# First layer of a four-layer graph network: z split into fp16 halves as rows, two crossbar transposes a tile in place of TensorE's

**Profiler page.** One profiled execution on the slowest core, in us unless ns is written; L12 is line 12 of the kernel. 1 busy time (PEld: TensorE's weight loads), 2 busy tenths in 40 slices (PEclk: granted clock), 3 DMA queues, 4 the chain that ended last, 5 costly groups with the idle time before them and its releaser, 6 DMA issues.

```text
span 2224.1 us, 36511 instructions
## 1 busy us (share of the span) xinstructions
PE 2187.8 (98%) x13793; PEld 1409.1 (63%) x13793; DVE 1461.2 (66%) x3322; ACT 931.2 (42%) x1289; POOL 857.0 (39%) x1067
## 2 busy tenths in 40 slices
PE   8999999999999999999999999999999999999997
PEld 4666666666666666666666666666666666666664
DVE  7888643433777765334699999765566667886563
ACT  4343343433445444333454544443334333343432
POOL 2111167513333331144455454443344412345462
PEclk9999999999999999999999999999999999999998
DMA  4534557553555554433656566676766747775562
GB/s 159 171 114 122 169 115 161 127 171 129 199 185 180 185 198 147 166 121 125 226 172 225 181 199 203 209 249 239 261 232 229 250 160 256 245 236 192 178 204 83
DMA packets 125860, 409.94 MB, mean 184 GB/s; under 512 B 22019, under 2 KB 22217, under 8 KB 125430
## 3 DMA queue, kind: packets, MB, share of 16 engines
q1 hardware_dynamic: 85318, 235.02, 31.5%
q0 software_dynamic: 40368, 172.60, 24.9%
HBM read 234.94 MB, written 179.89 MB: 187 GB/s over the span
## 4 chain that ended last, share of the span: by engine, by line
PE 89%; DVE 6%; issue 2%; ACT 1%; DMA 1%; POOL 1%; POOLq 0%; ACTq 0%; DVEq 0%; SPq 0%
PE ps_h L914 76%; PE ps_z L897 8%; PE ps_e L989 1%; PE ps_e L990 1%; DVE edge_mem L1155 1%; PE ps_e L979 1%; PE ps_e L980 1%; DVE bn L1073 1%; DVE z_lo L1125 1%; DMA rows<-row_out 1%; DMA row_in<-in_x 0%; ACT z L817 0%; DVE res L1144 0%; DVE res L1134 0%; ACT z_hi L809 0%
## 5 line engine op out<-in xcount | busy, mean ns | idle before, releaser
L914 PE MATMUL ps_h<-w_hi,z_hi 128*128 128x384 f16 x3792 | 926.8, 326 | 1.5 <-DVE w_lo L1064 1.5
L914 PE MATMUL ps_h<-w_lo,z_hi 128*128 128x384 f16 x3792 | 926.9, 326 | 0.0
L914 PE MATMUL ps_h<-w_hi,z_lo 128*128 128x384 f16 x3792 | 926.6, 326 | 0.0
L1125 DVE TENSOR_TENSOR z_lo<-ps_z,z_hi 128x768 f16<-128x768 f32 x316 | 301.6, 954 | 508.5 <-ACT z_hi L809 508.0
L914 PEld LDWEIGHTS ps_h<-w_lo,z_hi 128*128 128x128 f16 x3792 | 371.2, 98 | 245.7 <-issue 0.7
L914 PEld LDWEIGHTS ps_h<-w_hi,z_lo 128*128 128x128 f16 x3792 | 371.2, 98 | 245.6 <-issue 0.5
L914 PEld LDWEIGHTS ps_h<-w_hi,z_hi 128*128 128x128 f16 x3792 | 370.9, 98 | 223.3 <-issue 20.3
L804 ACT ACTIVATE row_out<-ps_h,grow 128x768 f32<-128x768 f32 x237 | 213.1, 899 | 646.8 <-PE ps_h L914 637.3
L897 PE MATMUL ps_z<-ident,z 128*128 128x128 f32 x1896 | 260.6, 274 | 1.5 <-DVE z_lo L1125 0.9
L809 ACT ACTIVATE z_hi<-ps_z 128x768 f16<-128x768 f32 x316 | 253.7, 803 | 1.7 <-PE ps_z L897 1.7
L897 PEld LDWEIGHTS ps_z<-ident,z 128*128 128x128 f32 x1896 | 224.9, 142 | 26.4 <-ACT z L817 3.4
(11 more groups left out here) (214 smaller groups left out, 2021.8 us busy)
## 6 DMA issues: line engine op xcount, KB each, us to landing
rows<-row_out SPq DMA_DIRECT2D x199, 384.0 KB, 3.9
row_in<-in_x SPq DMA_DIRECT2D x78, 384.0 KB, 3.6
rows<-e_out SPq DMA_DIRECT2D x60, 384.0 KB, 4.5
row_in<-rows SPq DMA_DIRECT2D x40, 384.0 KB, 4.4
x_rows<-pre SPq DMA_DIRECT2D x40, 384.0 KB, 3.2
res<-x_rows SPq DMA_DIRECT2D x40, 384.0 KB, 4.2
pure_rows<-row_out SPq DMA_DIRECT2D x39, 384.0 KB, 4.4
row_in<-pure_rows SPq DMA_DIRECT2D x39, 384.0 KB, 4.8
```

What stands on the lines that cost most here:

```text
L914: last = nc.tensor.matmul(ps_h[s][:, a, 0:HALF], zp[s][:, c, :], wp[:, c, a * HALF:(a + 1) * HALF], start=(c == 0 and zp is z_hi and wp is ...
L1125: V.tensor_tensor(pair3(z_lo[t.slot]), psum_pair(ps_z), pair3(z_hi[t.slot]), ALU.subtract).then_inc(z_lo_ready, 1)
```

**Starting point.**

| what | us |
|---|---|
| median of 3 runs | 2226.82 |
| lowest, highest | 2225.89, 2227.23 |
| the profiled execution's own time | 2225.99 |
| its span, from the first to the last instruction | 2224.1 |

**Task.**

```
h = relu(layernorm(x));  x1 = x + GAT(relu(GAT(h)))      # layers 1 and 2: h @ W, attention over edges
h = relu(layernorm(x1)); out = x1 + GCN(relu(GCN(h)))    # layers 3 and 4: h @ W, sum over edges
# x: 10000 x 768 float32; W: 768 x 768; 2500 edges (src, dst) plus one self-loop a node
```

**Patch.** Tiles 6 to 78 of layer 1 (`t.crossed`, 73 tiles) no longer go through `turn`, `upper_parts` and `low_parts`. ACT writes z as float32 rows (`make_z`) and at once a second time as fp16 rows (`make_half`), into the first half of a `res` buffer. DVE subtracts the two and writes the remainder as fp16 rows into the second half (`low_rows`). SP issues one crossbar transpose for each half, SBUF to SBUF, into a `x1_keep` buffer, in the form that the products take as weights (`cross_half`, `cross_rest`). `products` waits for both and reads them there.

Each step comes a window earlier: ACT's for tile w + 3 instead of w + 2, statistics for tile w + 4 instead of w + 3, x is loaded for tile w + 6 instead of w + 4, into four buffers (`row_in` and `row_x`) instead of two. `cross_half` stands in SP's window w for tile w + 3, `cross_rest` for tile w + 2. The 20 rank columns come 3 in 5 windows instead of 2 in 3, so that the last is in window 33 instead of 30 and all that follows is three windows later. The weights of layers 2 and 3 are loaded one sixth at a time in windows of their own, the masks in four parts. TensorE's `all_max` of layer 3 waits for `perm_ready`, and `statistics` for the `mean_var` of the tile two back.

```diff
         self.of = self.then = None
+        self.crossed = layer == 1 and g >= FIRST_CROSSED          # 6
-    rank_at = {2 + (3 * c) // 2: c for c in range(EC)}
+    rank_at = {2 + (5 * c) // 3: c for c in range(EC)}
+        z_cross = [b[:, :].bitcast(F16).rearrange("p (c q) -> p c q", q=P) for b in x1_keep]
+        z_half = [b[:, 0:D].bitcast(F16) for b in res]
+        x_rows_in = row_in + row_x
@@ SP @@
+            def cross_half(t):
+                s = t.xn % KEEP
+                sp.wait_ge(half_ready, t.xn + 1)
+                if t.xn >= KEEP:
+                    sp.wait_ge(h_ready, t.g - KEEP + 1)
+                sp.dma_start_transpose(z_cross[s][:, 0:KC, :], z_half[t.xn % 3][:, 0:D]).then_inc(half_crossed[s], 16)
+
+            def cross_rest(t):
+                s = t.xn % KEEP
+                sp.wait_ge(rest_ready, t.xn + 1)
+                sp.dma_start_transpose(z_cross[s][:, KC:2 * KC, :], z_half[t.xn % 3][:, D:2 * D]).then_inc(rest_crossed[s], 16)
@@ SP, window(w) @@
                 t = tile(w, 4)
-                if t and t.loaded and not t.by_pool:
+                if t and t.loaded and not t.by_pool and not t.crossed:
                     (load_x if t.layer == 1 else load)(t)
+                t = tile(w, 6)
+                if t and t.crossed:
+                    load_x(t)
                 t = tile(w, -1)
                 if t and t.stored:
                     store(t)
+                t = tile(w, 2)
+                if t and t.crossed:
+                    cross_rest(t)
+                t = tile(w, 3)
+                if t and t.crossed:
+                    cross_half(t)
@@ SP, the loop over windows @@
-                if w == 8:
-                    load_w(2)
+                if w >= 9 and w % 2 == 1 and w < 9 + 2 * KC:
+                    load_w(2, (w - 9) // 2)
-                if w == COUNTED + 3:
-                    load_masks()
+                if COUNTED + 3 <= w < COUNTED + 7:
+                    load_masks(w - COUNTED - 3)
-                if w == MASKS + 8:
-                    load_w(3)
+                if MASKS + 6 <= w < MASKS + 6 + KC:
+                    load_w(3, w - MASKS - 6)
@@ ACT @@
+            def make_half(t):
+                if t.xn >= 3:
+                    ago = t.xn - 3
+                    act.wait_ge(half_crossed[ago % KEEP], (ago // KEEP + 1) * 16)
+                nc.scalar.activation(z_half[t.xn % 3][:, 0:D], input_of(t)[:, :], ACT.Relu, bias=nmr[t.slot4][:, 0:1],
+                                     scale=rstd[t.slot4][:, 0:1]).then_inc(half_ready, 1)
-                if t := tile(w, 1):
+                t = tile(w, 1)
+                if t and not t.crossed:
                     upper_parts(t)
+                t = tile(w, 3)
+                if t and t.crossed:
+                    make_z(t)
+                    make_half(t)
@@ TensorE @@
+                if t.crossed:
+                    k = t.xn % KEEP
+                    pe.wait_ge(half_crossed[k], (t.xn // KEEP + 1) * 16)
+                    pe.wait_ge(rest_crossed[k], (t.xn // KEEP + 1) * 16)
+                    zh, zl = z_cross[k][:, 0:KC, :], z_cross[k][:, KC:2 * KC, :]
-                if t := tile(w, 1):
+                t = tile(w, 1)
+                if t and not t.crossed:
                     turn(t)
@@ DVE @@
+            def low_rows(t):
+                half = z_half[t.xn % 3]
+                dve.wait_ge(half_ready, t.xn + 1)
+                if t.xn >= 3:
+                    ago = t.xn - 3
+                    dve.wait_ge(rest_crossed[ago % KEEP], (ago // KEEP + 1) * 16)
+                V.tensor_tensor(half[:, D:2 * D], z[t.slot][:, :], half[:, 0:D], ALU.subtract).then_inc(rest_ready, 1)
```

More of the change, by code:

```diff
@@ L131, in number_tiles @@
             n["k"] += 1
-        if t.loaded:
+        if t.crossed:
+            t.xn = next_of("crossed") - 1
+        else:
+            t.tn = next_of("turned") - 1
+        if t.layer == 1:
+            t.in_slot, t.in_count = t.g % 4, t.g // 4 + 1
+        elif t.loaded:
             t.li = n["li"]
@@ L381, in build @@
         in_used = sem("in_used")
+        x_loaded = [sem(f"x_loaded{s}") for s in range(4)]
+        half_ready = sem("half_ready")
+        rest_ready = sem("rest_ready")
+        half_crossed = [sem(f"half_crossed{s}") for s in range(KEEP)]
+        rest_crossed = [sem(f"rest_crossed{s}") for s in range(KEEP)]
         x_ready = [sem(f"x_ready{s}") for s in range(2)]
@@ L479, in rows_free, with x_read, z_free, load_w @@
                 if ago.layer == 1:
-                    e.wait_ge(z_ready, ago.g + 1)
+                    x_read(e, ago)
                 else:
                     e.wait_ge(in_used, ago.k + 1)
+        def x_read(e, t):
+            if t.crossed:
+                e.wait_ge(half_ready, t.xn + 1)
+            else:
+                e.wait_ge(z_ready, t.g + 1)
+        def z_free(e, t):
+            if t.g >= 2:
+                ago = T[t.g - 2]
+                if ago.crossed:
+                    e.wait_ge(rest_ready, ago.xn + 1)
+                else:
+                    e.wait_ge(z_turned, ago.tn + 1)
         @block.sync
         def _(sp):
-            def load_w(layer):
-                if layer > 1:
+            def load_w(layer, c):
+                if layer > 1 and c == 0:
                     sp.wait_ge(w_ready, (layer - 1) * KC)
-                for c in range(KC):
-                    sp.dma_start(w_part(c), weight[layer][c * P:(c + 1) * P, :]).then_inc(w_loaded[c], 16)
+                sp.dma_start(w_part(c), weight[layer][c * P:(c + 1) * P, :]).then_inc(w_loaded[c], 16)
             def row_of(v):
@@ L591, in _ @@
                 if w == -2:
[L592 removed]
+                    for c in range(KC):
+                        load_w(1, c)
                     load_graph()
[L594 to L595 removed]
+                if w >= 9 and w % 2 == 1 and w < 9 + 2 * KC:
+                    load_w(2, (w - 9) // 2)
                 if w == COUNTED + 1:
                     store_dst()
[L598 to L599 removed]
+                if COUNTED + 3 <= w < COUNTED + 7:
+                    load_masks(w - COUNTED - 3)
                 if w == TURNED + 2:
@@ L611, in _ @@
                 if w == begin["2"] + 56:
-                    load_w(4)
+                    for c in range(KC):
+                        load_w(4, c)
                 window(w)
@@ L731, in window @@
                 t = tile(w, 3)
-                if t and t.layer in (1, 3):
+                if t and t.layer in (1, 3) and not t.crossed:
+                    norm_factors(t)
+                t = tile(w, 4)
+                if t and t.crossed:
                     norm_factors(t)
@@ L832, in window @@
                     evict(t)
-                if t := tile(w, 1):
+                t = tile(w, 1)
+                if t and not t.crossed:
                     upper_parts(t)
-                if t := tile(w, 2):
+                t = tile(w, 2)
+                if t and not t.crossed:
                     make_z(t)
+                t = tile(w, 3)
+                if t and t.crossed:
+                    make_z(t)
+                    make_half(t)
                 if gat and first and now is not None:
@@ L994, in all_max @@
                 pe.wait_ge(w_max, layer)
+                if layer == 3:
+                    pe.wait_ge(perm_ready, 1)
                 nc.tensor.matmul(w_max_ps, ones[:, :], w_diag, start=True, stop=True, skip_group_check=True).then_inc(w_max_all, 1)
@@ L1067, in loaded @@
             def loaded(t):
-                dve.wait_ge((pool_loaded if t.by_pool else sp_loaded)[t.in_slot], t.in_count * 16)
+                dve.wait_ge((x_loaded if t.layer == 1 else pool_loaded if t.by_pool else sp_loaded)[t.in_slot], t.in_count * 16)
             def statistics(t, rows):
                 s = t.slot
+                wait(dve, mean_var, t.ln - 1)
                 for a in range(2):
@@ L1386, in window @@
                     result(t)
-                if t := tile(w, 1):
+                t = tile(w, 1)
+                if t and not t.crossed:
                     low_parts(t)
+                t = tile(w, 2)
+                if t and t.crossed:
+                    low_rows(t)
                 if w == -1:
@@ L1403, in window @@
                         edge_max(layer, now)
-                if t := tile(w, 3):
+                t = tile(w, 3)
+                if t and not t.crossed:
                     (prepare_first if t.layer == 1 else prepare_third if t.layer == 3 else prepare_even)(t)
+                t = tile(w, 4)
+                if t and t.crossed:
+                    prepare_first(t)
                 if w in rank_at:
```

43 lines of the change are left out of this document (25 added, 18 removed).

**Predicted.** TensorE was taken to bound layer 1. From the profiled 2225.99 us, 48.2 for 73 tiles' transposes was subtracted and 6 for hold-ups added: 2183.8, 2184 for the median, in a range of 2175 to 2290.

**Effect.** The kernel now needs 1.4% less time.

The changed kernel takes 2194.77 us (median, 2193.4 to 2195.72) against 2227.03 us before: 0.9855 of the time, 95% interval 0.9838 to 0.9872. 2184 was forecast, in a range of 2175 to 2290. It is faster by 32 us where 43 had been worked out, and lies 2.8 us above the forecast's own range of 2176 to 2192.

What follows compares the result with a forecast made beforehand.

Steps and rivals of the forecast that it cites:

- the hold-ups: Layer 1 around the scatters and weight loads: TensorE loses 6 us to all waits together, from 0 to 15.
- What bounds the kernel, what is removed: Layer 1: TensorE's queue is the bound; 73 tiles lose transposes of 0.66 us each, 48.2 us, leaving 5.85 a tile.
- ScalarE and VectorE: Layer 1 tiles: ScalarE needs 2.9 of 5.85 us, VectorE is 88% full with three rank columns in five windows; both hidden.
- GpSimd: Scatter windows: 6.32 us each against 5.85, so it falls 9.4 us behind over 20 windows; TensorE should not feel it.
- The pause at the load behind the last scatter: At load_meta, SP waits for the last scatter, a remainder's transpose lands late and TensorE waits 3 to 4 us, once.
- SP's queue: Issuing the two transposes in each layer 1 window: below 2 us each, so that SP keeps up.
- The transposes' price: DMA engine time for a tile's two crossbar transposes in layer 1: taken as 1.5 us, gain gone at 3.2.
- The low end: Cheapest DMA price of a tile's two transposes: 1.3 us, from 384 KB at the rate of plain copies.
- the high end: Dearest DMA price of a tile's two transposes: 4.1 us, from 1536 runs of 256 bytes at 43 ns on 16 engines.
- this is hidden as long as a transpose takes under some 6 us from issue to landing: VectorE's remainder reaches SP nearly two windows ahead of the products, so falling 2.8 us behind for a while costs nothing.
- rival 1: Layer 1: SP's queue or the DMA engines hold the window between 5.85 and 6.5 us; 2192 to 2221 us, chance 0.17.
- rival 2: Layer 1: the transposes saturate the DMA engines, 7.4 us a tile at the high end; 2232 to 2300 us, chance 0.22.

**Why the prediction was right, and where it was not.**

The measured time lies in the stated range, and the gain per removed transpose is right. The forecast's own range was missed by 2.8 us, and the reason is one term, the hold-ups.

**What bounds the kernel, what is removed**: right. 0.66 us a tile read between two starts in the earlier trace rows, not the 0.82 of the row's length, is what the timeline (5.85 us a tile) and the run with 40 crossed tiles gave back.

**ScalarE and VectorE**: right; hidden. `make_half` took 1.02 us where the nearest row gave 0.93, `low_rows` 0.95 as expected. TensorE waits for neither up to 340 us, with VectorE at 57 of 60 us busy between 120 and 180.

**GpSimd**: the lag came, with 6.46 for 6.32 us a window (20 x 0.61 = 12.2 us where 9.4 had been worked out). That TensorE does not feel it is shown only where transposes have three windows (the run without remainders); for the changed kernel it is open, since GpSimd's period showed in SP's queue with plain copies. The pause at the load behind the last scatter is real: near 6 us in the run without remainders, most of it by the store and `evict` and not by the transpose that the prediction named. In the changed kernel SP's queue stood for only 4.1 us there, since TensorE had itself fallen behind.

**SP's queue**: right in kind. In the quiet part a transpose holds it 1.2 to 1.9 us, under the 2 that were assumed, and the queue is not the bound in the quiet part. In the stretch with scatters an issue took up to 3.8 us; that this is the DMA engines pushing back, not SP's own work, is argued from the same instruction taking 1.2 elsewhere, not shown.

**The transposes' price**: mis-sized. 1.5 us for the pair was taken from a range of 1.3 to 4.1. The quiet stretch gives 0.81 x 5.9 = 4.8 us of the DMA engines a window, less 0.39 x 6.51 = 2.5 for the load and the store: 2.2 to 2.3 us. The low end, 1.3, was too high as well, since two plain copies took 0.8. The packets confirm the count given for the high end: 21722 of under 512 B between 160 and 240 us, where 28 transposes of 768 pieces are 21504.

**The step that failed**: "I take 6 us for all hold-ups together, from 0 (both just fit) to 15". The term measured 17: 14.0 of waits, the rest slower tiles. It was built from two pauses at the ends of the scatters. The waits came in the middle, because a step before it did not hold there, "this is hidden as long as a transpose takes under some 6 us from issue to landing": among the scatters a remainder took 9.7 to 12.7 us, against a margin of 11.7. The prediction had no term for that. It asked instead whether the DMA engines have room, with 0.51, a mean over the layer, where the row of the scatter stretch has 0.60. With 0.60 (3.9 us), 1.2 for a sixth of the weights and 2.2 for the transposes, 7.3 us would have been wanted in a window of 5.85, and the sum would have warned.

That sum is still a warning only, since shares do not add up as work. The queues of the kernel before show it, first between 160 and 240 us, then between 300 and 345 with the scatters (packets, MB, share):

```profile
q1 hardware_dynamic: 3456, 9.44, 39.2%
...
q1 hardware_dynamic: 2016, 5.51, 58.1%
q0 software_dynamic: 864, 0.04, 1.6%
```

The plain loads and stores of q1 move the same bytes a microsecond (0.118 and 0.122 MB), and their packets take half as long again; the scatters' own queue has 1.6%. So the 1.4 us that the prediction divided by 512 rows to get 43 ns a piece was nearly all plain packets that took longer, and the high end of the price rested on a misreading. In the changed kernel the same step is from 80.8% to 125.8%.

**The rivals**: rival 1, a window between 5.85 and 6.5 held throughout, did not happen, though its range (2192 to 2221) holds the result. 57 tiles ran at 5.85 us, as forecast, and 16 at 6.94, above the 6.51 of before and with landing times of 10 us and more, as rival 2 has it. That the two together end 2.8 us into rival 1's range is arithmetic.

The figures of the Trainium skill that the prediction used can be set beside this. The Trainium skill (VectorE: DVE Perf Modes, The three transpose paths) has 1309 ns for one 128 x 128 block. One instruction over six blocks landed after 3.5 us here, so the blocks do not follow one another at that price. The Trainium skill (DMA: Bandwidth & Descriptors, Latency and other measured facts) gives 261 GB/s, or 350 to 400 in the contiguous case; the estimate from it was 1.0 to 1.5 us a pair. In this kernel, beside a load and a store, the pair took 2.2.

**What stays open**: why the scatters lengthen the other transfers so much. They do so without any transpose: in the kernel before, with their 12-byte rows under way, the stores' view between 300 and 345 us reads

```profile
DMA to landing us min/median/max: 7.0/7.9/8.5
```

against the 3.9 of the earlier trace rows. A scatter of wider rows, or of the same bytes in fewer of them, was not tried. Nor is it settled how much of a wait is the slow landing, how much the order of one queue, and how much GpSimd's period in that queue. Slow landing makes waits by itself (three scatters a window, where GpSimd is not late), and GpSimd's lag makes the pause at `load_meta`; for the waits between, the runs with half of the transposes, with plain copies and with every second tile each let more than one thing change.

**What to carry to other kernels.**

A removed instruction on a saturated engine is worth the distance between starts that it takes up, and the run that crossed 40 tiles agrees with it within its interval. What replaces it must fit in the busiest stretch, not in the mean one: before a resource is called free, take its share and the landing times row by row through the stages where something else runs beside it, and compare the landing time with the margin, counted in the new, shorter windows. Transfers that are handed over two windows ahead turn every landing of more than two windows into idle time of the consumer, so the small DMAs (12-byte scatters here) are worth spreading or moving before a new stream is added. Where that can't be done, the old way may be the better one for those tiles: the 16 tiles at 6.94 us lost 16 x 0.43 = 6.9 us against turning them on TensorE, an estimate that no run tested in this form (the nearest, every second tile turned, was some 6 us faster than the changed kernel).

**What the runs showed of the hardware.**

- A crossbar transpose of 128 x 768 fp16, SBUF to SBUF, held SP's queue 1.2 to 1.9 us at the issue (a plain DMA of 128 rows 0.33 to 0.58) and landed after 2.8 to 4.5 us in the quiet part. Two cost the DMA engines 2.2 us a tile, 1.4 more than two plain copies of the same bytes.
- Scatters of 128 rows of 12 bytes, four in some 6.5 us, doubled the landing time of 384 KB stores, 3.9 to 7.9 us, and raised the share of the plain queue from 39.2% to 58.1% at the same bytes a microsecond, while their own queue had 1.6%.
- Waits of 1.4 to 3 us of TensorE were followed by a granted clock of 0.91 over 20 us in several runs, those of 5.3 and 6.1 us by 0.83; a tile then took 7.7 instead of 5.85 us, and the lower level cost 1.7 to 3 us each time. It did not follow every wait: in the run without remainders one of 4 us left the clock at 1.00.
